# Score masks on VectorE instead of TensorE, and other places for the work at the two phase edges

## The chip, the cores and the metric

One core of a Trainium2 chip runs the whole kernel in one launch. The metric is the time on the device in microseconds (us), as the median over several runs; a separate, profiled execution gives the trace from which all rows here are read. The engines are called as the profile calls them: PE (TensorE, matmuls; PEld is its weight load), DVE (VectorE), ACT (ScalarE), POOL (GpSimd) and SP (which issues the DMAs).

## The reference, cut to what matters

Four sequences of 1024 tokens with 128 features go through half a gated feed-forward layer, an attention layer and half a feed-forward layer again, each on the layer norm of what comes before it.

```
x = x + 0.5 * ffn(layernorm(x))            # phase A, first part
x = x + attn(layernorm(x))                 # phase A, second part, and the attention turns
x = x + 0.5 * ffn(layernorm(x))            # last phase

ffn(x):  (silu(x @ wg.T) * (x @ wu.T)) @ wd.T            # int weights / 127, 384 hidden
attn(x): h = silu(x @ W1.T + b1) @ W2.T + b2
         q, k, v = split(h @ Wg.T + bg)                  # 16 heads of 64
         dots = q @ k.T * 64 ** -0.5
         dots = where(j >= i + 64, -inf, dots)           # j key, i query: the mask
         out  = softmax(dots) @ v                        # then @ Wo.T + bo
```

## The kernel before

Tokens go in chunks of 512 through phase A (eight chunks: layer norm, feed-forward, then the two matmuls that make the hidden state `h`). Then come 32 attention turns, one for each sequence and pair of heads (four sequences, eight pairs), and then the last feed-forward, chunk by chunk again.

A turn has eight steps, c = 0 to 7, one for each block of 128 queries; the blocks are taken in the order `at_step` (0, 7, 2, 6, 1, 5, 3, 4), so the number of keys that a step scores is 192, 1024, 448, 960, 320, 832, 576, 704. In every step PE scores both heads of the pair (`score`, each head into its own two PSUM banks, there is one such set), DVE takes the maximum of each row (`row_max`), ACT takes exp with the row sums (`exps`), DVE inverts the sums, and POOL normalises the probabilities (`normalise`). Three steps later PE transposes them in groups of four blocks (`turn`, two banks that alternate), and ACT takes the even groups and DVE the odd ones out of PSUM (`take`). Every second step multiplies the transposed probabilities of a pair of steps with the values (`attend`), and ACT, PE and DVE carry the result through the output projection into the residual (`attention_out`, `output`, `add_output`). Steps 1 to 6 also make the values of this turn and the keys and queries of the next (`project`; ACT writes the rounded part, DVE the remainder in `queries_keys_low`), all through one bank, `MISC`, so that each projection waits until the one before has been taken out of it.

The order on every engine is the order in which the code is written; there is no scheduler. Engines wait for one another by counted semaphores (`Tally`). The next score may start when ACT has finished both exps of the step before.

Before, the mask is part of the matmul group: `masks` (L783) multiplies an identity in bf16 with a triangle of large negative numbers into the columns of the score banks that a mask can touch, with `start=True`, and `score` (L790) accumulates onto it. The masks of a step stand at the end of the step before, and the wait for exp stands ahead of them.

At the first edge PE runs the last chunk's layer norm transposes, then the first turn's k0, k1 and q0 (`FIRST`, L70, L757), then the two matmuls of the hidden state, then q1 (L874). ACT loads its table for exp when it reaches the first exp. At the last edge PE waits until the last attention output is in the residual (L893), and transposes the first chunk of the last phase only then.

Of the kernel before, what the change touches and what calls it, by code (L numbers as in the profile page):

```python
# [7 lines left out]
BF16 = mybir.dt.bfloat16  # L8
# [28 lines left out]
def macaron(nc, x, w1t, b1, w2t, b2, wqkvt, bqk, bv, wot, bo, wgatet, wupt, wdownt, out):  # L37
# [32 lines left out]
    FIRST = (("k0", 4), ("k1", 5), ("q0", 6))  # L70
# [7 lines left out]
    def mask_pieces(c):  # L78

        lo, hi = at_step[c] * P + WINDOW, width[c]  # L80
        cuts = [lo] + [b for b in (BANK,) if lo < b < hi] + [hi]
        return [(a // BANK, a % BANK, a - lo, b - a) for a, b in zip(cuts, cuts[1:])]

    with ExitStack() as ctx:
# [7 lines left out]
        ident16 = sb("ident16", [P, P], BF16)  # L92
        mask16 = sb("mask16", [P, P], BF16)
# [17 lines left out]
        probst = [sb(f"probst{k}", [P, 2 * STEPS, 2 * P]) for k in range(2)]  # L111
        negmax = sb("negmax", [P, STEPS, 2])
# [40 lines left out]
        idle = sem("idle")  # L153

# [3 lines left out]
        def phase(name, lns):  # L158
# [24 lines left out]
        scored = T("scored", by_head)  # L183
# [20 lines left out]
            "vector": [maxed, inverted, taken[1], v_done, wo_added, qk_done],  # L204
# [100 lines left out]
        def _(pool):  # L305
            give_credits(pool, "gpsimd")
            nc.gpsimd.memset(ident[:], 0.0).then_inc(gp_const, 1)
            nc.gpsimd.memset(mask16[:], 0.0).then_inc(gp_const, 1)
# [5 lines left out]
            nc.gpsimd.affine_select(out=mask16[:], in_=mask16[:], compare_op=ALU.is_ge, fill=MASKED, base=-1,  # L314
                                    pattern=[[-1, P]], channel_multiplier=1).then_inc(gp_const, 1)
            pool.wait_ge(gp_const, 5)
            nc.gpsimd.tensor_copy(ident16[:], ident[:]).then_inc(gp_const, 1)
            pool.wait_ge(gp_const, 6)

# [59 lines left out]
        def _(act):  # L379
# [33 lines left out]
            def feed_forward(ph):  # L413
                copy_transposed(ph, "ln1", 0)
                for t in range(CHUNKS + 3):
# [9 lines left out]
                    if ph is pa and 0 <= t - 2 < CHUNKS:  # L425
                        copy_transposed(pa, "ln2", t - 2)
                        if t - 2 == CHUNKS - 1:
                            for name, bank in FIRST:
                                queries_keys(name, 0, 0, bank)
                        inner(t - 2)  # L430

# [40 lines left out]
            queries_keys("q1", 0, 0, 4)  # L472
# [9 lines left out]
            for c in range(PV_LAG):  # L482
                if c < T_LAG:
                    take(c + STEPS - T_LAG, 0, TURNS - 1)
                    if groups[c + STEPS - T_LAG] > 2:
                        take(c + STEPS - T_LAG, 2, TURNS - 1)
                if c in ATTEND_AT:
                    attention_out(ATTEND_AT[c], TURNS - 1)
# [4 lines left out]
        def _(dve):  # L493
# [43 lines left out]

            def feed_forward(ph):
# [8 lines left out]
                low(ph, 0)  # L547
                if ph is pa:
                    dve.wait_ge(loaded, 16 * 9)
# [4 lines left out]
                for t in range(CHUNKS + 2):  # L554
# [8 lines left out]
                    if 0 <= t - 1 < CHUNKS:  # L563
                        residual(ph, t - 1)
                        if ph is pa:
                            statistics(pa, "ln2", t - 1)

            feed_forward(pa)

            def row_max(c, i):  # L570

                for h in range(2):
                    dve.wait_ge(scored.sem, scored.after(f"{c}{HEADS[h]}", i))
                    src = banks[:, SCORE[h]:SCORE[h] + 2, :].rearrange("p b n -> p (b n)")[:, 0:width[c]]
                    nc.vector.tensor_reduce(negmax[:, c, h:h + 1], src, AX.X, ALU.max, negate=True).then_inc(maxed.sem, 1)  # L575
# [13 lines left out]

            def queries_keys_low(name, n, r, bank=MISC):  # L590

                kind, j = name[0], int(name[1])
                dve.wait_ge(qk_high.sem, qk_high.after(name, n))
                high, low = (t[:, j * BANK:(j + 1) * BANK] for t in (qt if kind == "q" else kt)[r])
                nc.vector.scalar_tensor_tensor(out=low, in0=banks[:, bank, :], scalar=bslot[r][:, 0:1] if kind == "q" else bslot[r][:, 1:2],  # L595
                                               in1=high, op0=ALU.add, op1=ALU.subtract).then_inc(qk_done.sem, 1)
# [48 lines left out]

            for name, bank in FIRST:
                queries_keys_low(name, 0, 0, bank)
# [276 lines left out]
```

## Time and profile before

| What | Before |
|---|---|
| median of 3 runs (lowest to highest) | 1389.04 us (1388.59 to 1392.15) |
| the profiled execution's own time | 1391.63 us |
| its span, first to last instruction | 1389.7 us |
| PE busy | 1346.3 us (97%) |
| DVE busy | 869.5 us (63%) |
| ACT busy | 827.7 us (60%) |
| POOL busy | 1041.3 us (75%) |
| mean granted clock of PE | 0.993 |

Matmuls are pipelined and their ends are modelled, so a busy PE is no measure of how close it is to its peak, and the length of a piece of PE work is better read from the start of one line to the start of the next. An idle engine off the chain costs nothing by itself. Times in the rows below count from the span's start.

### The profile page before, as it was taken

To read this page: it belongs to the slowest core of one execution; us is meant where nothing else is said; L and a number is where in the kernel's file an instruction comes from. 1 tells how busy PE (TensorE), PEld (TensorE's weight loads), DVE (VectorE), ACT (ScalarE), POOL (GpSimd) and SP (SyncE) were. 2 spreads that over 40 slices of the span, in tenths; PEclk is the share of its full clock that TensorE was granted. 3 is DMA by queue.
4 is the path that set the end of the run, shared out by engine and by line. 5 is a ranking of instruction groups with operands and counts; after the bars stand their busy time and mean duration, and the time that the engine had idled before them with its cause. 6 is when DMAs were issued, how large, how long until landed. Compare 5 with 4: busy or idle time off the path is not lost.

```text
span 1389.7 us, 33797 instructions
## 1 busy us (share of the span) xinstructions
PE 1346.3 (97%) x11538; PEld 1032.1 (74%) x11538; DVE 869.5 (63%) x1726; ACT 827.7 (60%) x1789; POOL 1041.3 (75%) x656
## 2 busy tenths in 40 slices
PE   5978999999999999999999999999999999999988
PEld 4846777777777777777777777777777777777767
DVE  5845666666666666666666666666666666666645
ACT  2435666666666666666666666666666666666532
POOL 6827777777777877778777778777777777778863
PEclk9988999999999999999999999999999999999999
DMA  3100000000000000000000000000000000000001
GB/s 113 43 0 22 22 23 21 21 21 21 3 18 21 21 21 21 21 21 21 21 21 19 2 21 21 21 21 21 21 21 21 21 21 8 13 21 0 1 9 54
DMA packets 31359, 29.47 MB, mean 21 GB/s; under 512 B 7009, under 2 KB 26338, under 8 KB 31330
## 3 DMA queue, kind: packets, MB, share of 16 engines
q1 hardware_dynamic: 31330, 29.09, 6.9%
q8 instruction: 17, 0.28, 0.1%
q14 instruction: 12, 0.10, 0.0%
HBM read 8.07 MB, written 2.10 MB: 7 GB/s over the span
## 4 chain that ended last, share of the span: by engine, by line
PE 93%; DVE 2%; ACT 2%; DMA 1%; issue 1%; POOL 0%; SPq 0%; ACTq 0%; DVEq 0%; POOLq 0%
PE banks L819 24%; PE banks L836 23%; PE banks L800 20%; PE banks L726 9%; PE banks L780 4%; PE banks L730 4%; PE banks L704 3%; PE banks L788 2%; PE banks L696 2%; PE banks L697 2%; DVE kt L595 1%; PE banks L686 1%; ACT probs L440 1%; ACT kt L386 1%; DMA xres<-in_x 1%
## 5 line engine op out<-in xcount | busy, mean ns | idle before, releaser
L370 POOL TENSOR_SCALAR probs<-probs,recips 128x320 f32<-128x320 f32 (+7 forms) x512 | 946.9, 1864 | 281.6 <-DVE recips L580 280.4
L575 DVE TENSOR_REDUCE negmax<-banks 128x1 f32<-128x320 f32 (+7 forms) x512 | 392.8, 809 | 158.7 <-PE banks L800 158.7
L448 ACT ACTIVATE probst<-banks 128x512 f32<-128x512 f32 (+1 forms) x416 | 241.7, 581 | 367.2 <-PE banks L819 363.2
L440 ACT ACTIVATE probs<-banks,negmax 128x320 f32<-128x320 f32 (+7 forms) x512 | 399.1, 784 | 18.5 <-DVE negmax L575 12.2
L819 PE MATMUL banks<-ident,probs 128*128 128x128 f32 x2752 | 389.5, 279 | 3.0 <-DVE probst L587 2.0
L819 PEld LDWEIGHTS banks<-ident,probs 128*128 128x128 f32 x2752 | 297.3, 141 | 66.3 <-issue 53.1
L836 PE MATMUL banks<-probst,vs 128*64 128x128 f32 (+1 forms) x3712 | 326.5, 327 | 0.6 <-DVE xres L613 0.6
L836 PEld LDWEIGHTS banks<-probst,vs 128*64 128x64 f32 x3712 | 231.1, 137 | 121.1 <-issue 52.9
L800 PE MATMUL banks<-kt,qt 64*128 64x512 f32 (+4 forms) x2496 | 299.4, 365 | 0.0
L587 DVE COPY probst<-banks 128x512 f32<-128x512 f32 x320 | 202.2, 632 | 99.7 <-PE banks L819 99.6
L800 PEld LDWEIGHTS banks<-kt,qt 64*128 64x128 f32 x2496 | 206.2, 186 | 46.8 <-issue 0.2
L726 PE MATMUL banks<-hslot,wslot 128*128 128x512 f32 x256 | 136.2, 616 | 1.6 <-ACT h_sb L411 0.8
L440 ACT ACTIVATION_READ_ACCUMULATOR probs<-banks,negmax 128x1 f32 x512 | 101.3, 198 | 0.0
L780 PEld LDWEIGHTS banks<-wo_sb,attn 128*128 128x128 f32 x512 | 72.1, 191 | 29.9 <-issue 29.2
L580 DVE RECIPROCAL recips<-sums 128x2 f32<-128x2 f32 x256 | 41.2, 161 | 83.7 <-ACT probs L440 81.3
L455 ACT ACTIVATE attn<-banks 128x256 f32<-128x256 f32 x128 | 48.9, 382 | 71.6 <-PE banks L836 71.6
L595 DVE SCALAR_TENSOR_TENSOR qt<-banks,bslot,qt 128x512 fp32r<-128x512 f32 x64 | 47.8, 747 | 59.8 <-ACT qt L386 59.8
L780 PE MATMUL banks<-wo_sb,attn 128*128 (+1 forms) x512 | 78.0, 275 | 0.5 <-ACT attn L455 0.5
L788 PE MATMUL banks<-mask,ident 128*128 128x128 bf16 (+1 forms) x576 | 70.2, 213 | 8.1 <-ACT probs L440 8.1
L595 DVE SCALAR_TENSOR_TENSOR kt<-banks,bslot,kt 128x512 fp32r<-128x512 f32 x64 | 47.8, 747 | 47.4 <-ACT kt L386 47.4
L730 PE MATMUL banks<-wslot,hslot 128*128 128x128 f32 x512 | 69.4, 280 | 0.0
L730 PEld LDWEIGHTS banks<-wslot,hslot 128*128 128x128 f32 x512 | 63.7, 196 | 1.0 <-issue 1.0
(59 smaller groups left out, 781.4 us busy)
## 6 DMA issues: line engine op xcount, KB each, us to landing
hslot<-h_sb SPq DMA_DIRECT2D x32, 512.0 KB, 3.2
wslot<-in_wqkvt SPq DMA_DIRECT2D x32, 128.0 KB, 3.0
wslot<-wq_sb SPq DMA_DIRECT2D x32, 64.0 KB, 2.6
y<-xres SPq DMA_DIRECT2D x8, 256.0 KB, 2.3
xres<-in_x SPq DMA_DIRECT2D x2, 256.0 KB, 3.6
wo_sb<-in_wot SPq DMA_DIRECT2D x1, 512.0 KB
wq_sb<-in_wqkvt SPq DMA_DIRECT2D x1, 512.0 KB
bslot<-bqk_sb SPq DMA_DIRECT2D x32, 1.0 KB, 1.9
```

The source lines that it names most:

```text
L370: nc.gpsimd.tensor_scalar(here, here, recips[:, c, h:h + 1], None, ALU.mult).then_inc(normed.sem, 1)
L440: nc.scalar.activation(probs[c, h][:, 0:width[c]], src, ACT.Exp, bias=negmax[:, c, h:h + 1], accum_out=sums[:, c, h:h + 1]).then_inc(exped ...
L448: nc.scalar.activation(probst[c // 2 % 2][:, 4 * g:4 * g + w, c % 2 * P:(c % 2 + 1) * P], banks[:, TRANSPOSED[g % 2], 0:w * P].rearrange(" ...
L575: nc.vector.tensor_reduce(negmax[:, c, h:h + 1], src, AX.X, ALU.max, negate=True).then_inc(maxed.sem, 1)
L587: nc.vector.tensor_copy(probst[c // 2 % 2][:, 4 * g:4 * g + w, c % 2 * P:(c % 2 + 1) * P], banks[:, TRANSPOSED[g % 2], 0:w * P].rearrange( ...
L595: nc.vector.scalar_tensor_tensor(out=low, in0=banks[:, bank, :], scalar=bslot[r][:, 0:1] if kind == "q" else bslot[r][:, 1:2], in1=high, o ...
L726: last = mm(bank, w, hslot[r][:, j * BANK:(j + 1) * BANK], start=True, stop=True)
L730: last = mm(bank[:, m * P:(m + 1) * P], hslot[r][:, toks], w, start=True, stop=True)
L780: last = mm(banks[:, ATTEND, (2 + b) * P:(3 + b) * P], attn[:, j, b * P:(b + 1) * P], w, start=True, stop=True)
L800: last = mm(banks[:, SCORE[h] + b, 0:z - a], qt[r][sq][half(h), at_step[c] * P:(at_step[c] + 1) * P], kt[r][sk][half(h), a:z], start=n == ...
L819: last = nc.tensor.transpose(banks[:, TRANSPOSED[g % 2], (t - 4 * g) * P:(t - 4 * g + 1) * P], probs[c, h][:, kb * P:(kb + 1) * P], ident[:])
L836: last = mm(banks[half(h), ATTEND, q], vs[r][:, kb, half(h)], probst[p % 2][:, 2 * kb + h, q], start=(kb == 0), stop=(kb == blocks[c1] - 1 ...
```

## The change

The masks go from PE to DVE. `mask` is now a float32 tile; the bf16 identity and mask are gone. `row_max` adds the mask to the scores in PSUM before it takes the maximum: in the even steps one operation over both heads once both are scored, in the odd steps (whose masked columns lie in the upper bank, `EARLY`) one operation for each head as soon as that bank is scored, for `score` now fills the upper bank first. A new semaphore, `masked`, stands between the mask and the maximum. In steps that attend, the third and fourth group of transposes now stand ahead of the attention product.

At the first edge k0 and k1 are projected a chunk earlier, q0 ahead of and q1 behind the last chunk's transposes, and the exp table is loaded by a one-column exp (`spare`) behind the last inner matmul. At the last edge the first chunk's transposes, their copy and their low part move into the last attention products, and the wait for the last residual moves to the one gate matmul whose bank it concerns.

```
-    FIRST = (("k0", 4), ("k1", 5), ("q0", 6))
+    FIRST = {"k0": 4, "k1": 5, "q0": 6, "q1": 3}
...
+    hidden_keys = [(q * P + WINDOW, w) for q, w in zip(at_step, width)]
+    EARLY = [lo >= BANK for lo, _ in hidden_keys]
...
+        scored = T("scored", [f"{c}{e}" for c in range(STEPS) for e in ("mAB" if EARLY[c] else "AB")])
+        masked = T("masked", range(STEPS))
...
             def row_max(c, i):
 
+                lo, hi = hidden_keys[c]
+                rows = banks[:, SCORE[0]:SCORE[0] + 4, :].rearrange("p (h b) n -> p h (b n)", h=2)
+                dve.wait_ge(scored.sem, scored.after(f"{c}m" if EARLY[c] else f"{c}B", i))
+
+                for heads in ([slice(0, 1), slice(1, 2)] if EARLY[c] else [slice(0, 2)]):
+                    here = rows[:, heads, lo:hi]
+                    hidden = mask[:, 0:hi - lo].unsqueeze(1).to_broadcast([P, here.shape[1], hi - lo])
+                    last = nc.vector.tensor_tensor(here, here, hidden, ALU.add)
+                last.then_inc(masked.sem, 1)
+                dve.wait_ge(masked.sem, masked.after(c, i))
                 for h in range(2):
...
-            def masks(c, i):
-
-                pe.wait_ge(exped.sem, exped.after(*(lambda t, s: (f"{s}B", t))(*back(i, c, 1))))
-                for h in range(2):
-                    for b, col, m0, w in mask_pieces(c):
-                        mm(banks[:, SCORE[h] + b, col:col + w], ident16[:], mask16[:, m0:m0 + w], start=True, stop=False, skip_group_check=True)
-
             def score(c, i, r):
 
-                masked = {b for b, _, _, _ in mask_pieces(c)}
+                n, s = back(i, c, 1)
+                pe.wait_ge(exped.sem, exped.after(f"{s}B", n))
...
-                for b, (a, z) in enumerate(zip(edges, edges[1:])):
+                parts = list(enumerate(zip(edges, edges[1:])))
+                for k, (b, (a, z)) in enumerate(reversed(parts)):
...
+                    if EARLY[c] and k == 0:
+                        last.then_inc(scored.sem, 1)
...
+                if turning and attending:
+                    turns_of(tc, ti, (2, 3))
                 if attending:
                     attend(ATTEND_AT[c], *((i, r) if c >= PV_LAG else (i - 1, 1 - r)))
...
-                if not (final and c == STEPS - 1):
-                    n, s = (i, c + 1) if c + 1 < STEPS else (i + 1, 0)
-                    masks(s, n)
...
+                        if t - 2 == CHUNKS - 1:
+
+                            act.wait_ge(pa.y1.sem, pa.y1.after("y", t - 2))
+                            nc.scalar.activation(spare[:], b1_sb[:], ACT.Exp, scale=0.0).then_inc(table, 1)
...
+                    if ph is pd and t == 0 and 1 + j == ATTEND:
+                        pe.wait_ge(wo_added.sem, wo_added.after("o3", TURNS - 1))
...
+                if c == 2:
+
+                    pe.wait_ge(exped.sem, exped.after(f"{STEPS - 1}B", TURNS - 1))
+                    transposed(pd, "ln1", 0)
+
             feed_forward(pd)
```

On DVE, the end of step 6 and the start of step 7 in a steady turn (a query eviction, the row maxima, copies of transposed groups, the reciprocal, the output addition, the next query eviction) read before:

```order
L595 SCALAR_TENSOR_TENSOR qt<-banks,bslot,qt 128x512 [waits qk_high]
L573 REGISTER_ALU
L575 TENSOR_REDUCE negmax<-banks 128x1 [waits scored]
L573 REGISTER_ALU
L575 TENSOR_REDUCE negmax<-banks 128x1 [waits scored]
L584 REGISTER_ALU
L587 COPY probst<-banks 128x4x128 [waits attended,turned]
L584 REGISTER_ALU
L587 COPY probst<-banks 128x4x128 [waits attended,turned]
```

and now, from the same eviction on:

```order
L553 SCALAR_TENSOR_TENSOR qt<-banks,bslot,qt 128x512 [waits qk_high]
L595 REGISTER_ALU
L600 TENSOR_TENSOR banks<-banks,mask 128x2x128 [waits scored]
L602 REGISTER_ALU
L604 REGISTER_ALU [waits masked]
L605 TENSOR_REDUCE negmax<-banks 128x1 [waits scored] x2
L614 REGISTER_ALU
L617 COPY probst<-banks 128x4x128 [waits attended,turned]
L614 REGISTER_ALU
L617 COPY probst<-banks 128x4x128 [waits attended,turned]
```

The mask operation and its wait stand between the eviction and the maxima, and so ahead of the two copies that PE waits for.

On PE, the first edge, from the outer matmul of the last chunk but one (weights `w_sb` on `y`) to the first scores (`kt`, `qt`), read before:

```order
L716 MATMUL banks<-y,w_sb 128x512
L686 MATMUL banks<-ident,xn_ln 128x128 x4
L726 MATMUL banks<-hslot,wslot 128x512 x3
L712 MATMUL banks<-x2t,w_sb 128x512
L716 MATMUL banks<-y,w_sb 128x512
L726 MATMUL banks<-hslot,wslot 128x512
L788 MATMUL banks<-mask,ident 128x128 x2
L800 MATMUL banks<-kt,qt 128x192 x6
```

and now, from the inner matmul ahead of it on:

```order
L751 MATMUL banks<-hslot,wslot 128x512
L737 MATMUL banks<-x2t,w_sb 128x512
L751 MATMUL banks<-hslot,wslot 128x512
L741 MATMUL banks<-y,w_sb 128x512
L751 MATMUL banks<-hslot,wslot 128x512
L709 MATMUL banks<-ident,xn_ln 128x128 x4
L751 MATMUL banks<-hslot,wslot 128x512
L737 MATMUL banks<-x2t,w_sb 128x512
L741 MATMUL banks<-y,w_sb 128x512
L824 MATMUL banks<-kt,qt 128x192 x6
```

The four projections (`hslot`, `wslot`) stand between the other matmuls, none of them behind the last outer one.

## Rows read from the trace of the kernel before

**Rows 1.** The page, chain that ended last, shares of the span by engine.
```profile
PE 93%; DVE 2%; ACT 2%; DMA 1%; issue 1%; POOL 0%; SPq 0%; ACTq 0%; DVEq 0%; POOLq 0%
```

**Rows 2.** Windows, PE: stretch, its length, busy (count), granted clock, DMA share, GB/s.
```profile
90.00:95.00 5.00, 4.44 (x9) 0.50 0.00 0
643.65:681.70 38.05, 38.05 (x341) 1.00 0.06 19
1334.50:1339.00 4.50, 4.42 (x12) 0.62 0.01 4
1341.00:1343.90 2.90, 2.87 (x12) 1.00 0.00 0
```

**Rows 3.** Timeline, PE, steps 6 and 7: start, length, line, operation, count, idle before.
```profile
663.02 0.29 PE L788 MATMUL banks<-mask,ident 128*128 128x64 bf16 x4
...
666.62 1.04 PE L819 MATMUL banks<-ident,probs 128*128 128x128 f32 x8
667.49 0.27 PE L788 MATMUL banks<-mask,ident 128*128 128x128 bf16 x2
667.70 1.28 PE L800 MATMUL banks<-kt,qt 64*128 64x512 f32 x12
...
672.68 0.58 PE L800 MATMUL banks<-kt,qt 64*128 64x192 f32 x6
```

**Rows 4.** Chain in order of time, one pair of masks: start, share in us.
```profile
657.42 0.11 PE banks L788 x2
```

**Rows 5.** Timeline, DVE, steps 6 and 7.
```profile
664.13 0.75 DVE L595 SCALAR_TENSOR_TENSOR qt<-banks,bslot,qt 128x512 fp32r<-128x512 f32 x1 [1.78 <-ACT qt L386]
664.80 1.41 DVE L575 TENSOR_REDUCE negmax<-banks 128x1 f32<-128x576 f32 x2
666.13 0.68 DVE L587 COPY probst<-banks 128x512 f32<-128x512 f32 x1
...
669.35 1.68 DVE L575 TENSOR_REDUCE negmax<-banks 128x1 f32<-128x704 f32 x2
```

**Rows 6.** Timeline, ACT, end of step 7's exp.
```profile
671.84 0.20 ACT L440 ACTIVATION_READ_ACCUMULATOR probs<-banks,negmax 128x1 f32 x1
```

**Rows 7.** Groups by line and shape, DVE: busy, mean ns of one, idle before.
```profile
L613 DVE TENSOR_TENSOR xres<-banks,xres 128x256 f32 x120 | 49.3, 411 | 2.0
...
L530 DVE TENSOR_TENSOR probst<-gated,banks 128x512 f32<-128x512 f32 x48 | 30.5, 683 | 17.1 <-PE banks L697 13.2 <-ACT gated L402 3.6 <-issue 0.2
```

**Rows 8.** Timeline, DVE, three tensor_tensor in a row in phase A.
```profile
65.61 1.88 DVE L530 TENSOR_TENSOR probst<-gated,banks 128x512 f32<-128x512 f32 x3 [0.70 <-ACT gated L402]
```

**Rows 9.** Waits: waiting line, releaser, us in total, times, longest.
```profile
PEld banks L726 <- DVE kt L595: 7.5, 30, 0.3
```

**Rows 10.** Timeline, PE, first edge.
```profile
90.56 1.12 PE L686 MATMUL banks<-ident,xn_ln 128*128 128x128 f32 x4 [2.20 <-DVE xn_ln L515]
91.47 5.10 PE L726 MATMUL banks<-hslot,wslot 128*128 128x512 f32 x6
96.41 1.02 PE L712 MATMUL banks<-x2t,w_sb 128*128 128x512 f32 x2
98.21 1.13 PE L716 MATMUL banks<-y,w_sb 128*128 128x512 f32 x2 [0.78 <-ACT y L407]
...
101.28 0.58 PE L800 MATMUL banks<-kt,qt 64*128 64x192 f32 x6
...
105.57 2.93 PE L800 MATMUL banks<-kt,qt 64*128 64x512 f32 x12
```

**Rows 11.** Timeline, ACT and DVE, the first step of the first turn.
```profile
103.09 1.28 ACT L440 ACT_TABLE_LOAD   x1 [1.13 <-DVE negmax L575]
...
102.67 0.61 DVE L575 TENSOR_REDUCE negmax<-banks 128x1 f32<-128x192 f32 x2
```

**Rows 12.** Timeline, PE, last edge: the last output product and the first gate matmul.
```profile
1331.21 0.71 PE L780 MATMUL banks<-wo_sb,attn 128*128 128x128 f32 x4 [0.47 <-ACT attn L455]
...
1334.58 0.50 PE L696 MATMUL banks<-xth,wff 128*128 128x512 f32 x1 [1.48 <-DVE xth L523]
```

More of the change, by code:

```diff
@@ L153, in macaron @@
         idle = sem("idle")
+        table = sem("table")
         class Phase:
@@ L536, in residual, with queries_keys_low @@
                                                op0=ALU.mult, op1=ALU.add).then_inc(ph.x1.sem, 1)
+            def queries_keys_low(name, n, r, bank=MISC):
+                kind, j = name[0], int(name[1])
+                dve.wait_ge(qk_high.sem, qk_high.after(name, n))
+                high, low = (t[:, j * BANK:(j + 1) * BANK] for t in (qt if kind == "q" else kt)[r])
+                nc.vector.scalar_tensor_tensor(out=low, in0=banks[:, bank, :], scalar=bslot[r][:, 0:1] if kind == "q" else bslot[r][:, 1:2],
+                                               in1=high, op0=ALU.add, op1=ALU.subtract).then_inc(qk_done.sem, 1)
             def feed_forward(ph):
@@ L588, in take @@
                                       banks[:, TRANSPOSED[g % 2], 0:w * P].rearrange("p (t q) -> p t q", q=P)).then_inc(taken[1].sem, 1)
[L590 to L596, printed above, removed]
             def values(name, n, r):
@@ L644, in step @@
                     evict(job, i, r, carry, more)
-            for name, bank in FIRST:
-                queries_keys_low(name, 0, 0, bank)
-            queries_keys_low("q1", 0, 0, 4)
+            queries_keys_low("q0", 0, 0, FIRST["q0"])
+            queries_keys_low("q1", 0, 0, FIRST["q1"])
             for c in range(STEPS):
@@ L664, in _ @@
                         take(c + STEPS - T_LAG, 3, TURNS - 1)
+                if c == 3:
+                    low(pd, 0)
                 if c in OUTPUTS:
@@ L754, in feed_forward @@
                         down(ph, t - 1)
+                        if ph is pa and t == CHUNKS:
+                            project("k0", 0, 0, FIRST["k0"])
                     elif ph is pa and 0 <= t - 2 < CHUNKS:
+                        project("q0", 0, 0, FIRST["q0"])
                         transposed(pa, "ln2", t - 2)
-                        for name, bank in FIRST:
-                            project(name, 0, 0, bank)
+                        project("q1", 0, 0, FIRST["q1"])
                     if ph is pa and 0 <= t - 2 < CHUNKS:
                         inner(t - 2)
-            pe.wait_ge(gp_const, 6)
+                    if ph is pa and t == CHUNKS:
+                        project("k1", 0, 0, FIRST["k1"])
+            pe.wait_ge(gp_const, 5)
             feed_forward(pa)
@@ L800, in score @@
                             last = mm(banks[:, SCORE[h] + b, 0:z - a], qt[r][sq][half(h), at_step[c] * P:(at_step[c] + 1) * P], kt[r][sk][half(h), a:z],
-                                      start=n == 0 and b not in masked, stop=n == 2, skip_group_check=True)
-                            if z == width[c] and n == 2:
+                                      start=n == 0, stop=n == 2, skip_group_check=True)
+                            if n == 2 and k == len(parts) - 1:
                                 last.then_inc(scored.sem, 1)
+                    if EARLY[c] and k == 0:
+                        last.then_inc(scored.sem, 1)
             def turn(c, g, i):
@@ L843, in turns_of, with step @@
                         turn(c, g, i)
-            def step(c, i, r, carry=True, more=True, final=False):
+            def step(c, i, r, carry=True, more=True):
                 ti, tc = back(i, c, T_LAG)
@@ L858, in step @@
                     misc_read(name, job_turn(name, t))
+                    if not carry and k == 0:
+                        done(pe, pa.h, "h", CHUNKS - 1)
                     project(job, job_turn(job, i), 1 - r if job_turn(job, 0) else r)
+                if turning and attending:
+                    turns_of(tc, ti, (2, 3))
                 if attending:
@@ L883, in _ @@
             for c in range(STEPS):
-                step(c, TURNS - 1, 1, more=False, final=True)
+                step(c, TURNS - 1, 1, more=False)
             for c in range(PV_LAG):
```

49 lines of the change are left out of this document (23 added, 26 removed).

## The prediction

> **What bounds the kernel now.** I read the chain that ended last first, then the window table, then the order of time on PE, DVE and ACT for one turn in the middle, then both phase edges. The chain lies on PE for 93% of the span [rows 1], and in a steady turn (38.05 us from mask to mask; there are 32) PE has no idle time at all [rows 2]. So a matmul taken from PE is time won, as long as nothing else is late when PE gets there. What could be late is the loop through the score banks: score on PE, row maximum on DVE, exp on ACT, next score. The reader should see in the rows of DVE and ACT how small its slack is: in step 7 ACT ends its last exp piece at 671.84 + 0.20 = 672.04, and PE starts step 0's score at 672.68, its masks about 0.2 us earlier [rows 3, 6]. Slack some 0.4 us.
>
> **The masks leave PE.** 18 bf16 matmuls a turn go (two before each score, four before step 6's). Two bounds for a pair of 128 columns: from first mask to first score 667.49 to 667.70, 0.21 us [rows 3], and 0.11 us by the chain [rows 4]. The 0.10 between them is the change over to the score's weights, which another predecessor may have to pay as well. I take 0.11, the row that holds the masks alone, and half of it for step 1's, which have half the columns; 0.21 stays as the other end.
> The Trainium skill, "TensorE: Matmul & The Clock Gate", section "Back-to-back issue gap", gives about 81 ns a matmul for pairs of weight load and 128-column matmul, so 0.16 us for a pair, an estimate from that page. It lies between the two rows; the sum by it is below, beside the rival that has more of the gap come back.
>
> **The masks come to DVE.** They are tensor_tensor operations that read and write the score banks. The trace has none that writes PSUM, so their price is bounded. Nearest rows: tensor_tensor from PSUM 128x256 0.411 us, 128x512 0.683 us [rows 7], so 1.06 ns an element and, as an estimate, 0.275 us at 128 columns. The even steps 0, 2, 4, 6 add one of 128x256: 0.41 us. The odd ones add one for each head, 128 columns (64 in step 1): of three 0.683 us in a row the trace shows 1.88 us, not 2.05 [rows 8], so each overlaps the next by 0.085, and two cost 0.275 + 0.19 = 0.47 us. The row maximum behind them waits for their end. Dearest row of that kind: 0.75 us (the scalar_tensor_tensor of 128x512) [rows 5], the upper bound. Below: nothing, if all of it hid; less than nothing is excluded, since no DVE operation goes.
> The rule that speaks against this: the Trainium skill, "VectorE: DVE Perf Modes", section "The DRAIN you can't avoid", has the next operation wait until the pipe is empty. By it a pair would cost 0.55, not 0.47, and the sum would lose 0.08 x 31 = 2.5 us. The 1.88 us row says otherwise, and I stay with it.
>
> **Where that lies on the path.** In steps 1 and 3 the odd masks start when the upper bank is scored and end while PE still fills the lower one: hidden. In steps 0 and 2 exp waits for ACT's own copy of a transposed group, which covers them. In steps 4 and 5 the same slide leaves PE about 0.1 us. Steps 6 and 7 have no such cover. DVE starts step 6's maximum at 664.80, straight behind the query eviction of 664.13, which is fixed by the end of the attention product at 663.02 [rows 3, 5]. With 0.41 us ahead of it, the copy of 666.13 [rows 5] starts at 666.54 and ends at 667.22; only then can PE write the last four transposes into that bank (eight start at 666.62, the masks behind them at 667.49 [rows 3]: 0.87 us, so 0.43 for four). They end at 667.65 where they ended at 667.49: step 6 gives back its own masks and 0.16 us more. Behind them on DVE wait a copy, a reciprocal, the output addition and the next query eviction; they all slide by 0.16. Step 7's maximum goes from 669.35 [rows 5] to 669.35 + 0.16 + 0.47 = 669.98, exp ends at 672.04 + 0.63 = 672.67, and with 0.10 for the change of weights step 0's score starts at 672.77 instead of 672.68. With a few hundredths for the two added waits I count this stretch as 0.12 us longer, although three groups of masks left it.
> In the rest of the turn masks of steps 1 to 5 go. Those of step 4 win nothing: the next projection already waits there for the key eviction on DVE, 30 times, 7.5 us together [rows 9], and that eviction hangs on the end of the attention product, not on PE's scores. Left are 0.055 + 3 x 0.11 = 0.385 us. A turn gains 0.385 - 0.12 = 0.27 us; 31 turns behind the first: 8.4 us. POOL gets its reciprocals up to 0.7 us later, and that is hidden: the normalised rows are used two or more steps later. The third group of step 1's transposes, moved ahead of the attention product, needs a copy ACT makes before exp, and costs nothing.
>
> **The first edge.** Now PE waits 2.20 us for the last chunk's normalised rows, then runs three projections (5.10 us) ahead of the inner product at 96.41 [rows 10]. k0, k1 and q0 move into earlier waits; k1's eviction stands before those rows on DVE, which I price at 0.2 us. From 90.76: transposes 0.5, q1 0.95, then 98.21 - 96.41 = 1.8 to the outer product and 0.95 for it: score 0 starts near 95.0 instead of 101.28, as q1 no longer follows the outer product. From there to score 1 it is now 105.57 - 101.28 = 4.29 us. Off go the table load, 1.28 us, which runs under the outer product; 0.8 us that the first maximum (102.67) waited for q1's eviction [rows 10, 11]; and step 1's masks, 0.22. On comes step 0's mask, 0.41. That makes 2.4, so score 1 starts near 97.4 instead of 105.57. I take 8.0 us. Bounds: 5 (PE at the lower clock again, one more wait) and 10 (score 1 and the projection behind it at full clock).
>
> **The last edge.** The transposes of the first chunk move ahead of the last attention product, so their copy and the low half run under it. The gate matmuls follow the last output product (1331.21 and about 0.5 for it) instead of starting at 1334.58: 2.9 us [rows 12]. Now their stretch has 4.42 us of PE work at a granted clock of 0.62, one chunk later 2.87 us at 1.00 [rows 2]. With the waits ahead of them gone I expect the upper level: 1.5 us more, 4.4 together; bounds 2.9 and 4.4. The sixth gate matmul waits for the output addition, which is over by then.
>
> **Sum.** 8.4 + 8.0 + 4.4 = 20.8 us off the profiled execution's own 1391.63 (span 1389.7): 1370.8. That execution lies 2.6 us over the median of 1389.04, so 1368 for the median; the times below are put down in the same way. Own range 1361 to 1377.
>
> **Rivals.**
> - The changeover is paid by the masks alone. For: nothing but masks stands before any score now. Against: the gap is there with masks of 64 columns too. Then 0.15 + 3 x 0.21 = 0.78 in the rest of the turn and about 0 in steps 6 and 7: 24 + 12.4, so 1353. By the 81 ns a matmul of the Trainium skill ("TensorE: Matmul & The Clock Gate", section "Back-to-back issue gap") it would be about 1360, an estimate.
> - The even mask is nearly free, so steps 6 and 7 do not slide. For: no row has its form. Against: all rows of DVE that read PSUM grow with their elements. 31 x 1.4 + 12.4 = 56 us: 1333.
> - The edges bring little: k1's eviction delays the last rows, the clock stays low. For: the granted clock was 0.50 in the old place [rows 2]. Edges 4 us: 1377.
> - The change does nothing that can be measured: masks at 0.55 to 0.65 us eat what the edges give: about 1389.
> - Slower: PSUM is dearer to write than to read, and steps 6 and 7 become the loop. Each 0.1 us over my price is paid in both steps, and from about 0.1 over it also in step 4 (its copy before the last transposes) and step 5. The gain of the edges is gone at 0.22 over it (0.63 for the even mask). At the upper bound 0.75, 0.3 over it, a turn loses 2 x 0.3 + 2 x 0.2 - 0.27 = 0.73: 22.6 - 12.4 = 10 us slower, 1399. For: the slack of 0.4. Against: rows 7.
>
> **How the numbers follow.** Forecast 0.36, changeover 0.22, nearly free 0.09, weak edges 0.13, nothing 0.09, slower 0.11. A measurement here can tell about 0.3% (4 us) from no change. Faster 0.80, same 0.09, slower 0.11. The range leaves out the nearly free case and the slower one: 1347 to 1389.
>
> **What would show it.** Right: no mask matmul on PE; DVE's mask near 0.41 us; in a steady turn PE idle before score 0 (on ACT) and before step 6's last transposes (on DVE), and nowhere else; a turn of 37.7 to 37.9 us; score 1 near 97; the gate matmuls straight behind the last output. Wrong: a mask above 0.6 us, PE idle in most steps, or a turn that is 1 us shorter.

## The result and the profile after

The changed kernel takes 1384.24 us (median of 4 runs, 1383.29 to 1386.46), the kernel before 1389.87 (4 runs, 1388.59 to 1392.15): a ratio of 0.9956, with a 95% interval of 0.9941 to 0.9972. It is faster, but by 6 us where 21 were forecast. The profiled execution has a span of 1382.7 us and took 1384.53, 7.1 us less than the 1391.63 of before.

The page's busy times and the shares of the chain that ended last, after:

```profile
PE 1318.7 (95%) x10962; PEld 977.5 (71%) x10962; DVE 976.5 (71%) x2110; ACT 827.9 (60%) x1790; POOL 1042.0 (75%) x655
...
PE 70%; DVE 13%; issue 9%; ACT 5%; DVEq 1%; DMA 1%; ACTq 0%; SPq 0%; POOL 0%; POOLq 0%
```

PE held 93% of the chain before [rows 1]; now it holds 70%, and DVE 13%. The windows of one steady turn (step 3's score to the next step 3's score), of the stretch of the first edge in which PE's granted clock is at its lower level, and of the first gate matmuls at the last edge show the three places of the change (stretch, its length, PE busy, granted clock, DMA share, GB/s):

```profile
642.03:680.24 38.21, 37.30 (x321) 1.00 0.06 19
...
100.00:105.00 5.00, 3.23 (x15) 0.50 0.01 3
105.00:110.00 5.00, 4.35 (x21) 0.50 0.43 137
...
1329.00:1332.00 3.00, 3.00 (x16) 1.00 0.00 0
```

The turn was 38.05 us with PE busy throughout [rows 2]. Now 0.75 us of work have left PE and 0.91 us of idle time have come, so that the turn is 0.16 longer. Over the 31 turns behind the first that is 5.0 us lost where 8.4 were to be won.

The edges gave about the time that was expected. On PE's timeline, the first edge, then the last (start, length, line, operation, count, idle before):

```profile
94.56 0.58 PE L824 MATMUL banks<-kt,qt 64*128 64x192 f32 x6
97.09 2.00 PE L824 MATMUL banks<-kt,qt 64*128 64x512 f32 x12 [1.96 <-ACT probs L449]
...
1328.68 0.71 PE L809 MATMUL banks<-wo_sb,attn 128*128 128x128 f32 x4 [0.47 <-ACT attn L464]
1329.15 0.48 PE L721 MATMUL banks<-xth,wff 128*128 128x512 f32 x1
```

Scores 0 and 1 start at 94.56 and 97.09; they were at 101.28 and 105.57 [rows 10]. Further on, the step 5 score of the first turn starts at 117.45 instead of 125.03, so 7.6 us remain of the 8.5. The gate matmul follows the output product at once, and its stretch runs at the upper clock level (1.00). From step 7's score of the last turn to the first gate matmul it is 20.21 us instead of 22.84, and from there to the end of the program's span 53.55 instead of 55.12: 2.6 + 1.6 = 4.2 us. The sum, 7.6 + 4.2 - 5.0 = 6.8, is what the profiled executions differ by (7.1), but for 0.3.

In the turn, most of the time is lost in steps 6 and 7, and some in step 4 (table below). DVE, then PE, after:

```profile
658.62 0.75 DVE L553 SCALAR_TENSOR_TENSOR qt<-banks,bslot,qt 128x512 fp32r<-128x512 f32 x1 [1.04 <-ACT qt L385]
659.29 0.42 DVE L600 TENSOR_TENSOR banks<-banks,mask 128x256 f32<-128x256 f32 x1
659.84 1.42 DVE L605 TENSOR_REDUCE negmax<-banks 128x1 f32<-128x576 f32 x2
661.18 0.68 DVE L617 COPY probst<-banks 128x512 f32<-128x512 f32 x1
662.61 0.69 DVE L617 COPY probst<-banks 128x512 f32<-128x512 f32 x1 [0.75 <-PE banks L845]
...
663.61 0.74 DVE L553 SCALAR_TENSOR_TENSOR qt<-banks,bslot,qt 128x512 fp32r<-128x512 f32 x1
664.26 0.49 DVE L600 TENSOR_TENSOR banks<-banks,mask 128x128 f32<-128x128 f32 x2
664.87 1.69 DVE L605 TENSOR_REDUCE negmax<-banks 128x1 f32<-128x704 f32 x2
```

```profile
657.50 1.30 PE L824 MATMUL banks<-kt,qt 64*128 64x64 f32 x12
...
661.91 0.66 PE L845 MATMUL banks<-ident,probs 128*128 128x128 f32 x4 [0.35 <-DVE probst L617]
662.50 1.29 PE L824 MATMUL banks<-kt,qt 64*128 64x192 f32 x12
...
667.72 0.58 PE L824 MATMUL banks<-kt,qt 64*128 64x192 f32 x6 [0.37 <-ACT probs L449]
```

Before, the maximum of step 6 started 0.67 us after the start of the query eviction [rows 5]; now it is 1.22. The mask itself takes 0.42, as forecast, but from its start to the maximum's it is 0.55: 0.13 us pass between the end of the one and the start of the other. In step 7 the pair takes 0.49, and the distance is 0.61. Over all turns the groups by line and shape (busy, mean ns of one, idle before) give:

```profile
L600 DVE TENSOR_TENSOR banks<-banks,mask 128x256 f32<-128x256 f32 x128 | 54.8, 428 | 68.2 <-PE banks L824 68.2
...
L600 DVE TENSOR_TENSOR banks<-banks,mask 128x128 f32<-128x128 f32 x192 | 47.2, 292 | 10.1 <-PE banks L824 10.1
```

So the operations cost little more than what the prediction took from rows 7 (411 ns, and 275 as an estimate), and it is the distance behind them that has to be explained. The first turn, which stands outside the loop, has the same instructions at a smaller distance; DVE after, steps 6 and 7 of that turn:

```profile
124.77 0.42 DVE L600 TENSOR_TENSOR banks<-banks,mask 128x256 f32<-128x256 f32 x1
125.23 1.42 DVE L605 TENSOR_REDUCE negmax<-banks 128x1 f32<-128x576 f32 x2
...
129.72 0.49 DVE L600 TENSOR_TENSOR banks<-banks,mask 128x128 f32<-128x128 f32 x2
```

0.46 us from start to start, 0.04 behind the mask's end. What differs is how the waits' values are had, and with it which instruction holds the wait for `masked`. In the unrolled turns the values are constants, and the maximum itself waits for the mask. In the loop they are computed from the loop's counter, and the wait sits on a register instruction, L604 in the list under "The change": it computes the value for the next wait, on `scored`, can run only when the mask is done, and the maximum runs only behind it. The trace has it (count, shortest, median and longest in ns, first and last start in us):

```profile
L604 DVEq ALU_OP  x360: 40/40/52, 134.3 to 1275.8; - x180
```

In step 6 above, the mask ends at 659.71, the register instruction starts at 659.75 and takes 0.04, and the maximum starts at 659.84. The experiments had to tell this from two other readings: that the masks were worth only 0.11 us a pair on PE, as forecast, and that DVE simply has too much work in its turn.

### The profile page after: what moved, and what is told of

Same layout as the page of the kernel before. It is cut to its first block, busy times and chain, and to the rows that moved or that the text cites. A ratio compares the mean times of both kernels' runs of the same rounds, so it can differ in the third digit from the quotient of the medians.

```text
span 1382.7 us, 33649 instructions
## 1 busy us (share of the span) xinstructions
PE 1318.7 (95%) x10962; PEld 977.5 (71%) x10962; DVE 976.5 (71%) x2110; ACT 827.9 (60%) x1790; POOL 1042.0 (75%) x655
## 4 chain that ended last, share of the span: by engine, by line
PE 70%; DVE 13%; issue 9%; ACT 5%; DVEq 1%; DMA 1%; ACTq 0%; SPq 0%; POOL 0%; POOLq 0%
PE banks L845 18%; PE banks L862 17%; PE banks L824 14%; PE banks L751 6%; DVE negmax L605 4%; PE banks L755 4%; PE banks L809 3%; PE banks L729 3%; DVE banks L600 2%; DVE qt L553 2%; ACT probs L449 2%; PE banks L721 2%; DVE kt L553 2%; DVE probst L617 2%; PE banks L722 2%
## 5 line engine op out<-in xcount | busy, mean ns | idle before, releaser
L845 PE MATMUL banks<-ident,probs 128*128 128x128 f32 x2752 | 401.6, 280 | 14.7 <-DVE probst L617 13.6
L824 PE MATMUL banks<-kt,qt 64*128 64x512 f32 (+4 forms) x2496 | 302.9, 368 | 16.1 <-ACT probs L449 16.0
L824 PEld LDWEIGHTS banks<-kt,qt 64*128 64x128 f32 x2496 | 193.6, 186 | 76.7 <-issue 36.1
L600 DVE TENSOR_TENSOR banks<-banks,mask 128x128 f32<-128x128 f32 (+2 forms) x384 | 113.6, 327 | 80.2 <-PE banks L824 79.2
```

Source lines behind the costliest of these rows:

```text
L824: last = mm(banks[:, SCORE[h] + b, 0:z - a], qt[r][sq][half(h), at_step[c] * P:(at_step[c] + 1) * P], kt[r][sk][half(h), a:z], start=n == ...
L845: last = nc.tensor.transpose(banks[:, TRANSPOSED[g % 2], (t - 4 * g) * P:(t - 4 * g + 1) * P], probs[c, h][:, kb * P:(kb + 1) * P], ident[:])
```

## The experiments

Four of them (the edges alone, no masks, the split wait, masks of steps 4, 6 and 7 on PE) ran on one chip, where the kernel before took 1392.36 us (median of 7 runs); the others on another, where it took 1391.93 us (12 runs). The lengths of the steps, from score to score in a steady turn, in us (read from PE's timelines as above). The loop's body holds two turns, which are not quite alike: steps 0, 4 and 7 differ by up to 0.10 us from one turn to the next. Each row shows the same one of the two in all columns, and the last row is the mean of the 30 turns in the loop:

| step | before | after | edges alone | no masks | wait order | split wait | 4, 6, 7 on PE | split, deferred |
|---|---|---|---|---|---|---|---|---|
| 0 | 2.92 | 2.85 | 2.91 | 2.86 | 2.86 | 2.86 | 2.86 | 2.85 |
| 1 | 6.30 | 6.05 | 6.28 | 6.04 | 6.04 | 6.04 | 6.04 | 6.05 |
| 2 | 3.72 | 3.62 | 3.71 | 3.60 | 3.60 | 3.60 | 3.60 | 3.60 |
| 3 | 5.70 | 5.48 | 5.70 | 5.48 | 5.48 | 5.48 | 5.71 | 5.49 |
| 4 | 4.18 | 4.45 | 4.18 | 4.29 | 4.37 | 4.32 | 4.07 | 4.31 |
| 5 | 5.78 | 5.54 | 5.78 | 5.53 | 5.54 | 5.54 | 5.77 | 5.54 |
| 6 | 4.46 | 5.00 | 4.54 | 4.44 | 4.89 | 4.85 | 4.54 | 4.85 |
| 7 | 4.98 | 5.22 | 5.00 | 4.78 | 5.13 | 5.02 | 4.78 | 4.79 |
| turn | 38.04 | 38.21 | 38.10 | 37.02 | 37.91 | 37.71 | 37.36 | 37.48 |
| mean turn | 38.03 | 38.18 | 38.08 | 37.02 | 37.86 | 37.65 | 37.40 | 37.47 |

**The edges alone.** The changed kernel with all masks as matmuls again, at the head of `score`:

```diff
+ mm(banks[:, SCORE[h] + b, col:col + w], ident16[:], mask[:, m0:m0 + w], start=True, stop=False, skip_group_check=True)
- start=n == 0, stop=n == 2, skip_group_check=True)
+ start=n == 0 and b not in by_pe, stop=n == 2, skip_group_check=True)
```

> The changed kernel with every mask back on PE as a matmul (in bf16, ahead of its score), so only the two phase edges are changed. My theory (the edges came in as forecast, the steady turn lost): a steady turn is again 38.05 us as before, and the time is 1389.9 - 7.6 - 4.2 = 1378 us. Rival (the edges gave less than the trace of the changed kernel seems to show, and the masks are neutral): about 1384 us, as the changed kernel.

1382.05 us (1381.25 to 1384.19), ratio 0.9935 (0.9918 to 0.9951): 10.3 us less than before. That lies between the theory's 1378 and the rival's 1384; the kernel before took 2.5 us more on this chip than the 1389.9 from which the theory starts. Its turn:

```profile
636.22:674.32 38.10, 38.10 (x341) 28.51 (x339) 24.31 (x44) 24.05 (x54) 29.59 (x17) 1.00 0.06 19
```

(after PE's busy time come those of PEld, DVE, ACT and POOL). PE has no idle time, as before. Its profiled execution is 10.2 us shorter than the one of before; with 0.05 us a turn lost (1.6 us) the edges bring 11.8, as the 7.6 + 4.2 read from the trace after. All that the change gains comes from here.

**The masks alone.** The kernel before with its old edges, and only the masks on DVE.

```diff
+ last = nc.vector.tensor_tensor(here, here, hidden, ALU.add)
+ last.then_inc(masked.sem, 1)
+ dve.wait_ge(masked.sem, masked.after(c, i))
...
- masks(s, n)
```

> The kernel before with the masks moved to DVE as in the change (the order of its scores, the new semaphore and the order of the transposes in steps that attend with it), both phase edges as before. My theory (the masks alone cost 0.16 us a turn, and the gain of the change is all from the edges): 31 x 0.16 = 5 us slower than before, ratio 1.003 to 1.004. Rival (the two parts help each other and the masks are no loss): ratio 1.000 or less.

1396.99 us (9 runs, 1393.83 to 1400.1), ratio 1.0048 (1.0032 to 1.0065): slower, by 5 us between the medians, as the theory had it. Its turn is 38.15 us, which makes 3.1 us of it. On DVE, step 6:

```profile
668.97 0.42 DVE L574 TENSOR_TENSOR banks<-banks,mask 128x256 f32<-128x256 f32 x1
669.52 1.42 DVE L579 TENSOR_REDUCE negmax<-banks 128x1 f32<-128x576 f32 x2
```

The distance is again 0.55. The profiled execution is 5.0 us longer than that of before: 2.5 us up to the first turn's step 5 score (127.57 instead of 125.03), 3.7 from there to step 7's score of the last turn, 0.2 from there to the first gate matmul, and 1.5 less behind it, although nothing was changed there. PE at the last edge, and the window of the gate matmuls (stretch, its length, PE busy, granted clock, DMA share, GB/s):

```profile
1341.07 0.50 PE L700 MATMUL banks<-xth,wff 128*128 128x512 f32 x1 [1.48 <-DVE xth L518]
...
1341.00:1343.90 2.90, 2.83 (x12) 1.00 0.00 0
```

PE waits 1.48 us ahead of them as before, and still the granted clock is 1.00, where before it was 0.62 [rows 2]. From the first gate matmul to the end of the span it is 53.63 us, as after the change (53.55). So the 1.6 us that the last edge won by the clock can't be put down to the change.

The two parts multiply to 0.9935 x 1.0048 = 0.998, with intervals that reach the 0.9956 of both together. So the half that was to bring 8.4 us costs some 5.

**No masks at all.** The wait and the additions on DVE are left out; nothing is masked, so the future keys are seen.

```diff
-     last = nc.vector.tensor_tensor(here, here, hidden, ALU.add)
- last.then_inc(masked.sem, 1)
- dve.wait_ge(masked.sem, masked.after(c, i))
```

> The changed kernel without any mask (no mask operation on DVE and none on PE, so keys that should be hidden count in the softmax). It gives what PE's masks cost with nothing in their place. My theory: seven groups of 0.20 to 0.22 us and one of 0.15 come back, less the 0.22 us of step 4 that the wait for the key eviction takes: 38.05 - 1.6 + 0.22 = 36.7 us a turn, 1378 - 42 = 1336 us. Rival (0.11 us a pair): 37.3 us a turn, 1356 us.

1347.34 us (2 runs, 1347.04 and 1347.65), ratio 0.9681 (0.9661 to 0.97).

```profile
629.62:666.64 37.02, 36.83 (x322) 27.35 (x320) 24.32 (x44) 24.24 (x53) 29.62 (x17) 1.00 0.06 20
```

It lies between the 1336 of one theory and the 1356 of 0.11 us a pair, and the table tells why. Steps 1, 3, 5 and 7, which held the masks of the next step and now end with the attention product, get 0.26, 0.22, 0.25 and 0.20 us shorter, the whole gap of [rows 3] and not the 0.11 of [rows 4]. Step 2 gives 0.12, step 6 nothing (0.02), and step 4 gets 0.11 longer. Together the turn is 1.03 us shorter. That step 6 gives nothing is not its masks' doing: with the masks still on PE but all else as in the changed kernel (the edges alone) it is 4.54 us. Against that column steps 1, 3, 5 and 7 give 0.22 to 0.25, steps 2 and 6 0.11 and 0.10, and step 0, with step 1's half masks, 0.05. So a pair costs PE its own 0.11 us behind transposes, and the whole gap behind the attention product. DVE's masks cost 38.21 - 37.02 = 1.19 us a turn, and 1.16 of it stand in three steps: 4 (+0.16), 6 (+0.56) and 7 (+0.44).

**The order of the two waits.** The same waits on the same values; only the first half's wait on `scored` goes ahead of the wait on `masked`:

```diff
+ dve.wait_ge(scored.sem, scored.after(f"{c}A", i))
  dve.wait_ge(masked.sem, masked.after(c, i))
  for h in range(2):
-     dve.wait_ge(scored.sem, scored.after(f"{c}{HEADS[h]}", i))
+     if h:
+         dve.wait_ge(scored.sem, scored.after(f"{c}B", i))
```

DVE's instructions behind the mask are then

```
L602 REGISTER_ALU
L603 REGISTER_ALU [waits scored]
L607 TENSOR_REDUCE negmax<-banks 128x1 [waits masked]
```

so that the register work is done while the mask runs, and the maximum itself waits for it.

> The changed kernel with the two waits ahead of the maximum in the other order: first the one on the first head's scores, then the one on the mask. Nothing else. In the turns written out (the first and the last) the changed kernel's maximum starts 0.45 to 0.47 us after an even mask's start and 0.52 behind an odd pair's, in the loop 0.54 to 0.58 and 0.61; in the loop a register instruction that works out the next wait's value stands between the wait on the mask and the maximum. My theory (the missing 0.09 us is that register instruction, done only after the mask has arrived): now it is done while the mask runs, the distances in the loop fall to 0.46 and 0.52, steps 4, 6 and 7 win about 0.09, 0.10 and 0.12, a turn of 37.9 us, and 31 x 0.3 = 9 us off the changed kernel: ratio to before 0.989. Rival (the time is the way of the mask's result through PSUM and the semaphore): 0.55 and 0.61 as before, ratio 0.995.

1377.12 us (1375.09 to 1377.87), ratio 0.9899 (0.9875 to 0.9923); the theory said 0.989, and the interval does not touch that of the change (0.9941 to 0.9972). DVE in a steady turn, steps 6 and 7:

```profile
657.01 0.42 DVE L600 TENSOR_TENSOR banks<-banks,mask 128x256 f32<-128x256 f32 x1
657.46 1.42 DVE L607 TENSOR_REDUCE negmax<-banks 128x1 f32<-128x576 f32 x2
...
661.89 0.48 DVE L600 TENSOR_TENSOR banks<-banks,mask 128x128 f32<-128x128 f32 x2
662.41 1.69 DVE L607 TENSOR_REDUCE negmax<-banks 128x1 f32<-128x704 f32 x2
```

0.45 and 0.52 instead of 0.55 and 0.61: what the unrolled turns of the changed kernel have. In this run the unrolled turns went the other way; DVE, steps 6 and 7 of the first turn:

```profile
126.65 0.42 DVE L600 TENSOR_TENSOR banks<-banks,mask 128x256 f32<-128x256 f32 x1
127.18 1.42 DVE L607 TENSOR_REDUCE negmax<-banks 128x1 f32<-128x576 f32 x2
...
131.67 0.48 DVE L600 TENSOR_TENSOR banks<-banks,mask 128x128 f32<-128x128 f32 x2
132.25 1.69 DVE L607 TENSOR_REDUCE negmax<-banks 128x1 f32<-128x704 f32 x2
```

0.53 and 0.58 instead of 0.46 and 0.52. No register instruction stands there: the wait for the mask now sits on a semaphore instruction of its own (L603, 0.02 us) ahead of the maximum. So what decides is where the wait for the mask sits. On the maximum itself, it starts 0.03 us behind the mask's end, in the loop and outside; behind a semaphore instruction that holds the wait 0.10; behind a register instruction that holds it 0.12. How much of that the instruction takes, and how much the step from it to the maximum, is open.

**One mask and one wait for each head.** The first head's maximum then needs the first mask alone, and starts while the second ends.

```diff
- masked = T("masked", range(STEPS))
+ masked = T("masked", by_head)
+ for h in range(2):
+     here = rows[:, h, lo:hi]
+     nc.vector.tensor_tensor(here, here, mask[:, 0:hi - lo], ALU.add).then_inc(masked.sem, 1)
+ for h in range(2):
+     dve.wait_ge(masked.sem, masked.after(f"{c}{HEADS[h]}", i))
```

> The changed kernel with one mask operation for each head in every step, and the maximum of the first head waiting for the first head's mask alone, so that the second head's mask runs in the time of that wait. In the changed kernel the maximum starts 0.55 us after the start of an even mask of 0.42 us and 0.61 us after the start of an odd pair of 0.49 us, so about 0.13 us after the mask's end. My theory (that 0.13 us is the way of the semaphore from the end of the mask to the waiting instruction): with other work in it, mask start to maximum start falls to about 0.47 us in all steps, steps 6 and 7 win 0.25 us together and step 4 about 0.05, a turn of 37.9 us, 1374 us. Rival (DVE starts an operation late behind any other that touches the same banks, wait or not): still 0.6 us, a turn of 38.2 us or more, 1384 us.

1368.23 us (1367.86 to 1370.06), ratio 0.9834 (0.9817 to 0.985), 24 us less than before. DVE, step 6:

```profile
652.52 0.49 DVE L599 TENSOR_TENSOR banks<-banks,mask 128x128 f32<-128x128 f32 x2
652.93 1.42 DVE L603 TENSOR_REDUCE negmax<-banks 128x1 f32<-128x576 f32 x2
```

Two operations take 0.07 us more than one, and yet the maximum starts 0.41 us behind the first, where the theory had 0.47 and the rival 0.6. That is still 0.12 behind the end of the first mask (0.29): the delay behind the wait is there as before, and the second mask runs in it.

Over the three kernels the table follows one rule. Against no masks, step 6 gets longer by the whole distance from mask to maximum (0.55, 0.45 and 0.41 give +0.56, +0.45, +0.41), step 7 by all but 0.17 of it (0.61, 0.52, 0.41: +0.44, +0.35, +0.24), and step 4 by what is over some 0.38 (+0.16, +0.08, +0.03).

**Masks of steps 4, 6 and 7 on PE, the others on DVE.** If those three steps carry the cost, the masks there are cheaper as matmuls, as `ON_PE = (4, 6, 7)` in the code of the first experiment makes them, with `if c not in ON_PE:` around DVE's.

> The changed kernel with the masks of steps 4, 6 and 7 as matmuls on PE again and those of steps 0, 1, 2, 3 and 5 on DVE (one bf16 mask tile for both). My theory (a mask group taken from PE gives back its whole gap of 0.15 to 0.22 us, and DVE's mask is only on the path in steps 4, 6 and 7): score to score, the steps lose 0.07 (step 0), 0.25 (1), 0.10 (2), 0 (3), 0.20 (4), 0 (5), 0 (6), 0.22 (7), a turn of 38.05 - 0.84 = 37.2 us, and with the edges 1378 - 26 = 1352 us. Rival (a pair of masks costs PE no more than 0.11 us, as I forecast): 38.05 - 0.5 = 37.55 us a turn, 1363 us. Rival (DVE's load as such slows the turn, wherever the masks stand): no shorter than 38.05 us, 1378 us or more.

1361.11 us (1359.89 to 1361.59), ratio 0.9778 (0.9762 to 0.9794). The theory said 1352, and 0.11 us a pair 1363. That the second is nearer does not speak for it: of the theory's 9 us, 4 lie in its base (1378, where the edges alone took 1382) and 5 in the turn (37.36 instead of 37.2).

```profile
630.96:668.32 37.36, 37.36 (x329) 27.87 (x328) 26.20 (x53) 24.24 (x53) 29.59 (x17) 1.00 0.06 19
```

PE is busy throughout again, with 0.69 us less to do than before. The three steps get their time back (4.07, 4.54, 4.78 against 4.45, 5.00, 5.22), and pay for it in steps 3 and 5, where the masks of steps 4 and 6 stand: 5.71 and 5.77, 0.23 each. Step 3's is had back in step 4, which is 0.22 shorter than with no masks. Step 7's stand in step 6 and cost 0.10 against no masks.

**The split wait, and the last query eviction behind step 7's maximum.** In step 7 the masks stand behind an eviction (663.61 in the trace after). What it makes is for the next turn.

```diff
- if job[0] in "kq":
+ if job[0] in "kq" and job != "q1":
+ if c == 7: evict("q1", i, r, carry, more)   # behind row_max
```

> The kernel with one mask and one wait for each head (the earlier run), and the remainder of q1 taken out of PSUM after step 7's maximum instead of ahead of it. It asks what is late in step 7 once the wait is hidden: score to score, step 6 is there 4.85 us and step 7 5.02, against 4.44 and 4.78 without any masks. My theory (step 7 waits because its masks and maximum stand behind a query eviction of 0.66 us on DVE): step 7 falls to about 4.78, a turn from 37.71 to 37.47 us, 7 us, ratio to before 0.978. Rival (step 7 is late because step 6's last transposes are late): 5.0 us as now, ratio 0.983.

1361.69 us (1360.79 to 1362.6), ratio 0.9789 (0.9766 to 0.9811). On DVE, step 7:

```profile
653.87 0.49 DVE L599 TENSOR_TENSOR banks<-banks,mask 128x128 f32<-128x128 f32 x2
654.27 1.69 DVE L603 TENSOR_REDUCE negmax<-banks 128x1 f32<-128x704 f32 x2
655.88 0.74 DVE L553 SCALAR_TENSOR_TENSOR qt<-banks,bslot,qt 128x512 fp32r<-128x512 f32 x1
```

Step 7 goes from 5.02 to 4.79 us, which is its length with no masks: once the eviction makes room, the masks of this step are hidden. The turn is 37.48 us, where the theory had 37.47. DVE's load is the same as with the split wait (27.41 us a turn in both windows), so in this step it was not the load that cost, but what stands ahead of the maximum.

**The same, with step 6's masks on PE** (`ON_PE = (6,)`).

> The same with step 6's masks alone back on PE (one bf16 mask tile for both). My theory (in step 6 the eviction cannot be moved, since the next projection waits for it; PE pays 0.22 us there and DVE 0.41): a turn of 37.3 us, ratio to before 0.975, about 1.5 us below the version with steps 4, 6 and 7 on PE. Rival (PE is paid for twice, no gain over the version with masks on DVE in all steps): ratio 0.978 or more.

1359.12 us (1355.52 to 1359.74), ratio 0.9774 (0.9751 to 0.9797), 32.8 us less than before. The turn is 37.27 us (37.28 in the mean), where the theory had 37.3: against the split and deferred version, step 5, which now holds the masks, is 0.23 longer (5.77) and step 6 0.42 shorter (4.43). It beats both kernels. Its turn is also shorter than those of the two versions beside it (37.36 and 37.48), but the ratios (0.9778 and 0.9789) are too near to its own to tell them apart by the times.

## Why the prediction was right and wrong

- **What bounds the kernel** was right: PE's own work, and the loop through score, maximum, exp. With the masks gone from both engines the turn gets 1.03 us shorter and PE still has only 37.02 - 36.83 = 0.19 us of idle time in it.
- **The masks on PE, 0.11 us a pair:** right behind transposes (0.10 and 0.11), too low behind the attention product, where four of the groups stand. There the other end of its bounds, 0.21, was right (0.22 to 0.25): behind the masks' own 0.11 the changeover was theirs alone, as the rival had it. Its time (1353) was still wrong, since that holds for half of the groups only, step 4's masks win nothing, and DVE's side was dearer. The estimate of 0.16 from the Trainium skill, "TensorE: Matmul & The Clock Gate", section "Back-to-back issue gap", lies between the two and near neither.
- **The masks on DVE, 0.41 and 0.47 us:** 0.42 and 0.49.
- **"A few hundredths for the two added waits":** this is the step that failed. It held where the maximum itself waits for the mask (0.03 us), as in the unrolled turns; in the loop it is 0.12 to 0.13, paid in step 6, in step 7 and in part in step 4. The prediction had no term for the register instruction on which that wait sits. Swapping the two waits gave back 0.30 us (38.21 to 37.91) of the 0.43 by which the turn missed, 0.16 longer instead of 0.27 shorter. The Trainium skill says under "VectorE: DVE Perf Modes", section "The DRAIN you can't avoid", that a semaphore between chained operations costs nothing extra. This trace does not agree: the mask, which does not wait for the eviction ahead of it, starts 0.08 us before that ends (659.29 and 658.62 + 0.75); the maximum, which waits for the mask, starts 0.03 behind the mask's end at best, and 0.12 in the loop.
- **Steps 6 and 7, 0.12 us longer:** from the start of step 6 (where its masks or, now, its score begins) to step 0's score it was 9.66 and is 667.72 - 657.50 = 10.22, so 0.56 longer. Of the 0.44 above the forecast, 0.25 is the two distances (0.55 and 0.61 against 0.41 and 0.47), less the 0.03 allowed for the waits. Another 0.11 is around the last four transposes of step 6: they start 0.05 behind the end of DVE's copy (661.86, 661.91), and the next copy 0.70 behind their start (662.61). Before, that copy came 1.07 behind the start of all eight (667.69), which less the 0.43 for four is 0.64. And 0.05 is the change to step 0's score, 0.15 behind ACT's last piece (667.57) instead of 0.10. The remaining 0.03 I can't place.
- **The rest of the turn, 0.385 us shorter:** 0.40 in the trace (38.05 - 9.66 against 38.21 - 10.22), but out of other parts, so that the agreement is luck. Steps 1 and 3 gave about twice what was forecast for a pair (0.25 and 0.22), and step 4 lost 0.27. That step 4's masks win nothing was right. The row of that wait, after:

```profile
PEld banks L751 <- DVE kt L553: 13.9, 30, 0.5
```

It was 7.5 us [rows 9]: 0.21 us more in each of 30 turns, which is the pair of masks. The prediction also left PE 0.1 us to spare behind step 4's masks on DVE; by the rule above there was none left even at the forecast price of 0.41, and they cost 0.16.
- **The first edge, 8.0 us:** 7.6. Score 0 at 94.56 (forecast 95.0), score 1 at 97.09 (97.4). Of the 8.5 us won there 0.9 are lost again by the step 5 score: step 1 is 1.1 shorter than before, steps 2 and 3 are 1.6 longer, and step 4 0.35, most of which a steady turn loses too. Steps 2 and 3 fall where the granted clock is 0.50 (100 to 110 us); before it was 0.50 from 90 to 95 [rows 2] and 0.51 from 105 to 110. That this is the cause wasn't tried.
- **The last edge, 4.4 us:** 4.2, in the two halves named (2.6 and 1.6 for 2.9 and 1.5). The first half is the change's. The second came by luck: the prediction had the clock rise because the waits ahead were gone, and in the run with the masks alone it was at the upper level with the waits still there.
- **The rivals.** "Slower" had the place of the loss and roughly its size in the turn: dearer by 0.14 over my price, paid in steps 6 and 7 and from there also in step 4. It did not have the cause, since PSUM is hardly dearer to write (428 ns against 411) and the time lies behind the operation. Its condition of 0.22 over the price, from which the edges' gain would be gone, wasn't reached. "Nothing" had masks of 0.55 to 0.65 us, which is what the distance is, but the turn ate 5.0 us of the edges' 11.8 and not all. A nearly free mask and edges of 4 us are excluded by the 0.42 and the 11.8.

Of the signs named ahead, PE's idle time before step 6's last transposes and before score 0 came as told, on DVE and ACT (0.35 and 0.37 us). "Nowhere else" did not hold: another 0.19 stands ahead of step 4's projection, on the key eviction. The turn of 37.7 to 37.9 us came only where the wait's order was changed (37.91) or the wait split (37.71).

## What to carry to other kernels

Moving work off the busiest engine pays where the receiving engine has slack in that very step: look for the step whose maximum, eviction or copy is already the last to arrive, and move only the others, or first take from in front of it what can be later. In a loop, put the wait that comes last directly on the instruction that needs it, and waits that are long satisfied, with the register work for their values, ahead of it, and look in the list of instructions where each wait came to sit: the same swap helped in the loop (0.55 to 0.45 us) and hurt in the unrolled turns (0.46 to 0.53). And to price work that is to leave an engine, look at each place where it stands: the gap around it may go with it or stay.

## What the hardware showed that I had not expected

- When an operation on DVE waits for the one ahead of it, it matters which instruction holds the wait. The maximum started 0.03 us behind the mask's end where it held the wait itself, 0.10 behind a semaphore instruction that held it, and 0.12 behind a register instruction that held it. In the loop, the order of two waits was worth some 8 us (0.9956 to 0.9899).
- What a pair of 128-column bf16 matmuls ahead of fp32 scores holds PE for depends on what stands before it: 0.22 to 0.25 us behind the attention product, 0.10 and 0.11 behind transposes (the edges alone against no masks).
- tensor_tensor from PSUM back into PSUM costs nearly what it does from PSUM into SBUF: 428 ns for 128x256, against 411.
